# Re-laying the self-attention stages of a three-part decoder layer on eight cores: load order, casts, folded weights, maxima and the row of maxima

## Chip, cores and metric

The kernel runs on the 8 cores of one Trainium2 chip; each core takes 4 of the 32 batch elements and the cores don't talk to each other. The metric is device time in microseconds of the slowest core. Before the change it is 163.85 us, the median of 3 runs (163.25 to 164.33).

## What is computed

For x of 32 x 56 x 128 and a context of 32 x 1500 x 96, in float32:

```python
x = layernorm(x + self_attention(x))        # causal, 16 heads of 8, 4 key groups, then @ Wp.T + bp
x = layernorm(x + cross_attention(x, ctx))  # 8 heads of 64, softmax over 1500 context rows
x = layernorm(x + moe(x))                   # 8 experts, top 2 by softmax gate, and one shared expert
```

## The kernel before

Each core holds 4 batch elements as 2 pairs of 112 rows (PT = 112). The order of the work is one list of items that `schedule()` writes (L61); every engine walks the same list and issues the items that it has a stage for, so the list sets the order on each engine, and semaphores tie the engines together. Nothing is reordered at run time: an engine that waits for an item holds back all its later ones. SyncE (SP) issues loads: first a fixed series (L409 to L422), then reloads of `ct_raw`, `v_raw` and `w_raw` as their buffers come free, again in the order of the list.

The stages up to the first `("scores", 0, 0)` are the prologue. For pair 0, in order of dependence:

- `fill` (L687): matmuls of zeros that keep TensorE busy. `S0k`, `S0q` (L462, L453): keys, values and queries from `xt` and `sw`. Each high part is taken by ScalarE (`k_hi`, `q_hm`), the rest by VectorE (`k_s`, four 32-row pieces, `v_s`, `q_s`).
- `S1` (L471): scores for the row maxima, one matmul of the mask and one of the keys in each of four steps; VectorE reduces each to `m_pl` (L857). `S2` turns the maxima, `S3` forms the scores again, ScalarE takes exp into `p_s` (L726), `S4` sums over keys, `O` turns back, VectorE divides (`rl_s`, `o_s`).
- `S5`, `S6`, `stats1`, `x1`: projection, residual, mean and variance (`mv`, L882); POOL makes `rstd` with two instructions (L1044, L1046), VectorE `x_ln` (L886).
- `S7`, `S8`: `x_ln` is turned, and `qk_prod` (the folded query and key weights) takes it to the queries `xq_hi` (ScalarE) and `xq_lo` (VectorE, L898).
- `max` (L598): 12 matmuls of 500 context columns with 112 queries, each reduced by VectorE (L904) out of one of two PSUM banks; then `negm` (L907), and `mrow` (L544) turns its 4 columns into one row that ScalarE copies into row 96 of `xq_hi` (L751).

`prod_qk` and `prod_vo` (L579, L588) form the folded weights from `wqk_f` and `wvo_f`, in two halves each, and ScalarE copies them out. Pair 1 has the same stages, spread between the maxima of pair 0 and over the loop below.

`ct`, `v` and `w` split what was loaded into a high and a low part: ScalarE copies the high part (L708), POOL subtracts (L1064 for `ct_lo`, L1070 for `v_lo`, L1076 for the 9 pieces `gu_lo`, `wd_hl` of the expert weights). The item `("v", 0, 0)` waits for `v_ld`, the load of `v_raw` (L399, 125 partitions); `w_raw` has two buffers.

The loop then runs over n = 0 to 3 (batch element) and t = 0 to 11 (tiles of 125 context rows): `scores`, exp twice on ScalarE (`p_hi`, `p_whole`), VectorE `p_lo` (L912), and `sums` into `ps_u`; the maxima of element n + 1 and the splits of later loads lie between. After it come the experts: `gu`, `hid`, `turn`, `split`, `down`, and the last norm.

VectorE starts with 4 memsets and 3 casts of masks (L1016 to L1024), ScalarE's queue issues `cst` and then the query part of `sw` (L822, L823), and SP's series begins:

```python
sp.dma_start(xt[:, :], x_t).then_inc(xt_ld, 16)
sp.dma_start(sw[:, Q_COLS:], s_w[:, Q_COLS:]).then_inc(swk_ld, 16)
sp.dma_start(wqk_f, x_wqk).then_inc(wqk_ld, 16)
load_ct(0, 0)
```

Of the kernel before, what the change touches and what calls it, by code (L numbers as in the profile page):

```python
# [57 lines left out]
CONST_COLS = 128 + 3 + 2 * PT + EX


def schedule():  # L61
# [18 lines left out]
    groups("S1", 0, 0, 1, 2, 3)  # L80
    add(("fill", 3, 0), ("ct", 0, 0), ("S2", 0), ("S0k", 1), ("S3", 0, 0), ("S3", 0, 1), ("S0q", 1), ("S3", 0, 2),
        ("S3", 0, 3))
    groups("S1", 1, 0, 1)
# [1 line left out]
    add(("S1", 1, 2), ("fill", 2, 0), ("O", 0), ("S1", 1, 3), ("S5", 0), ("S6", 0), ("stats1", 0), ("S2", 1),
        ("prod_qk", 1), ("x1", 0), ("fill", 3, 0), ("S7", 0), ("S8", 0, 0), ("xq_lo", 0, 0), ("S8", 0, 1),
        ("xq_lo", 0, 1), ("w", 0), ("ct", 0, 1))

    between = {0: [("S3", 1, 0), ("ct", 0, 2)], 1: [("S3", 1, 1)], 2: [("prod_vo", 0)], 3: [("S3", 1, 2), ("v", 0, 0)],
               4: [("w", 1), ("S3", 1, 3)], 5: [("prod_vo", 1)], 6: [("S4", 1, 0), ("S4", 1, 1), ("S4", 1, 2), ("S4", 1, 3)],  # L90
               7: [("v", 0, 1)], 8: [("O", 1), ("w", 2)], 9: [("ct", 1, 0)], 10: [("w", 3)], 11: [("v", 0, 2), ("fill", 2, 2)]}
    for k in range(MAXES):
# [89 lines left out]
def bass_decoder_layer(nc, x_t, x_n, ctx_n, ctx_t, s_w, s_wp_t, s_bias, x_wqk, x_wvo, gate_w, w_all, consts, out):  # L182
    with ExitStack() as ctx:
# [255 lines left out]
        def _(pe):  # L439
# [139 lines left out]
            def prod_qk(item, half):  # L579
                if half == 0:  # L580
                    pe.wait_ge(wqk_ld, 16)
                for k in range(XH // 2):
                    h = half * XH // 2 + k
                    q, kk = wqk_f[:, h * C:(h + 1) * C], wqk_f[:, XH * C + h * CX:XH * C + (h + 1) * CX]
                    ins = mm(ps_b[0][:, half, k * CX:(k + 1) * CX], q, kk, start=True, stop=True)
                ins.then_inc(prod_full, 1)

            def prod_vo(item, half):  # L588
                if half == 0:
# [1 line left out]
                pe.wait_ge(qk_set, half + 1)
                for k in range(XH // 2):
                    h = half * XH // 2 + k
                    v, o = wvo_f[:, h * CX:(h + 1) * CX], wvo_f[:, XH * CX + h * C:XH * CX + (h + 1) * C]
                    ins = mm(ps_b[0][0:CX, half, k * C:(k + 1) * C], v, o, start=True, stop=True)
                ins.then_inc(prod_full, 1)
# [568 lines left out]
```

## Time and profile before

| what | value |
|---|---|
| median of 3 runs | 163.85 us |
| the profiled execution, its own time | 162.68 us |
| its span on the slowest core (core 3) | 160.9 us |
| spans of the 8 cores | 158.5 to 160.9 us |
| TensorE busy | 141.2 us (88%) |
| VectorE, ScalarE, POOL busy | 111.9 (70%), 89.3 (56%), 61.6 us (38%) |

The span is from the first to the last instruction of one core; the time of the execution is 1.78 us longer. All times below are of core 3 in this execution, counted from the start of its span, unless another core is named.

### The profile page before, as it was taken

The numbers are of one execution on the slowest core, as the hardware profiler recorded it, in microseconds if no ns is written. First come the engines' busy times: TensorE is split into PE (matmuls) and PEld (weight loads), VectorE is DVE, ScalarE is ACT, GpSimd is POOL, SyncE is SP. The second block draws the span as 40 slices with busy tenths as digits, with TensorE's granted clock in tenths as the row PEclk, the third lists the DMA queues.
The fourth block names the chain that finished last, engine by engine and source line by source line (L and its number), as shares of the span: only waits on it lengthen the run. The fifth ranks groups of instructions, "written<-read, shape, count | busy, mean of one in ns | idle before, by whom it ended". The sixth has DMA issues, their size and how long they took to land.

```text
span 160.9 us, 2253 instructions; the slowest of 8 cores (158.5 to 160.9 us)
## 1 busy us (share of the span) xinstructions
PE 141.2 (88%) x759; PEld 105.3 (65%) x759; DVE 111.9 (70%) x231; ACT 89.3 (56%) x157; POOL 61.6 (38%) x68
## 2 busy tenths in 40 slices
PE   6698888897897799998899999999799997999960
PEld 2174636663564587886678878798587775867840
DVE  6457564768189948389997898749747597788552
ACT  3031521885597067879587776676758723444420
POOL 7014003499989421754573802623460001401001
PEclk9999999999999789999999999999999999999998
DMA  6899620055565601310430001300000000000000
GB/s 117 187 222 231 162 78 0 0 144 145 147 112 182 194 5 48 94 52 4 110 128 2 0 0 17 130 0 0 0 4 0 0 0 2 0 2 4 14 0 14
DMA packets 4819, 10.26 MB, mean 64 GB/s; under 512 B 676, under 2 KB 2900, under 8 KB 4808
## 3 DMA queue, kind: packets, MB, share of 16 engines
q1 hardware_dynamic: 4520, 9.68, 23.0%
q10 hardware_dynamic: 288, 0.45, 1.5%
q8 instruction: 6, 0.10, 0.3%
q14 instruction: 5, 0.04, 0.1%
HBM read 10.01 MB, written 0.11 MB: 63 GB/s over the span
## 4 chain that ended last, share of the span: by engine, by line
PE 59%; DVE 26%; DMA 4%; issue 4%; POOL 3%; ACT 2%; POOLq 0%; SPq 0%; DVEq 0%
DVE mx L904 6%; DVE p_lo L912 6%; PE ps_a L604 6%; PE ps_u L640 5%; PE ps_u L642 4%; PE ps_u L641 4%; PE ps_b L625 4%; PE ps_b L626 4%; PE ps_b L627 4%; DMA sw<-in_s_w 4%; DVE r_ln L927 3%; PE ps_b L683 2%; PE ps_a L658 2%; PE ps_a L660 2%; PE ps_a L659 2%
## 5 line engine op out<-in xcount | busy, mean ns | idle before, releaser
L904 DVE TENSOR_REDUCE mx<-ps_a 112x1 f32<-112x500 f32 x48 | 31.1, 672 | 12.9 <-PE ps_a L604 12.7
L912 DVE TENSOR_TENSOR p_lo<-p_whole,p_hi 125x896 fp32r<-125x896 f32 x24 | 32.2, 1346 | 5.5 <-ACT p_whole L798 5.5
L796 ACT ACTIVATE p_hi<-ps_b 125x896 fp32r<-125x896 f32 x24 | 22.1, 920 | 23.3 <-PE ps_b L627 23.1
L604 PE MATMUL ps_a<-ct_hi,xq_hi 96*112 96x500 f32 x48 | 18.7, 416 | 4.1 <-DVE mx L904 3.2
L798 ACT ACTIVATE p_whole<-ps_b 125x896 f32<-125x896 f32 x24 | 21.9, 913 | 0.0
L1070 POOL TENSOR_TENSOR v_lo<-v_raw,v_hi 125x384 fp32r<-125x384 f32 x12 | 13.2, 1100 | 18.3 <-ACT v_hi L708 18.2
L1044 POOL TENSOR_TENSOR rstd<-mv,eps 112x1 f32<-112x1 f32 x6 | 3.2, 538 | 43.7 <-DVE mv L882 43.7
L640 PE MATMUL ps_u<-p_hi,v_hi 125*97 125x448 f32 x48 | 18.4, 383 | 0.2 <-DVE p_lo L912 0.2
L1064 POOL TENSOR_TENSOR ct_lo<-ct_raw,ct_hi 96x500 fp32r<-96x500 f32 x12 | 15.9, 1326 | 6.0 <-ACT ct_hi L708 6.0
L625 PE MATMUL ps_b<-xq_hi,ct_hi 97*125 97x448 f32 x48 | 18.1, 377 | 0.0
L626 PE MATMUL ps_b<-xq_lo,ct_hi 96*125 96x448 f32 x48 | 17.9, 372 | 0.0
L642 PE MATMUL ps_u<-p_hi,v_lo 125*96 125x448 f32 x48 | 17.8, 370 | 0.0
L627 PE MATMUL ps_b<-xq_hi,ct_lo 96*125 96x448 f32 x48 | 17.7, 370 | 0.0
L641 PE MATMUL ps_u<-p_lo,v_hi 125*97 125x448 f32 x48 | 17.7, 370 | 0.0
L604 PEld LDWEIGHTS ps_a<-ct_hi,xq_hi 96*112 96x112 f32 x48 | 8.2, 175 | 9.5 <-issue 7.4
L811 ACT ACTIVATE p_s<-ps_a 112x256 f32<-112x256 f32 x18 | 6.9, 385 | 12.9 <-PE ps_a L660 12.8
L1076 POOL TENSOR_TENSOR gu_lo<-w_raw,gu_hi 128x768 fp32r<-128x768 f32 x6 | 11.2, 1862 | 7.0 <-ACT gu_hi L708 7.0
L683 PE MATMUL ps_b<-wd_hl,v_hi 128*112 128x256 f32 x36 | 10.4, 341 | 0.4 <-DVE v_lo L998 0.4
L625 PEld LDWEIGHTS ps_b<-xq_hi,ct_hi 97*125 97x125 f32 x48 | 9.0, 188 | 2.5 <-ACT xq_hi L708 0.5
L993 DVE SCALAR_TENSOR_TENSOR ct_raw<-ps_a,wt,p_s 112x256 f32<-112x256 f32 x16 | 7.7, 482 | 4.2 <-ACT p_s L811 3.9
L626 PEld LDWEIGHTS ps_b<-xq_lo,ct_hi 96*125 96x125 f32 x48 | 9.2, 191 | 1.0
L627 PEld LDWEIGHTS ps_b<-xq_hi,ct_lo 96*125 96x125 f32 x48 | 9.1, 191 | 0.9
...
## 6 DMA issues: line engine op xcount, KB each, us to landing
...
p_whole<-in_x_wqk SPq DMA_DIRECT2D x1, 448.0 KB, 7.7
p_whole<-in_x_wvo SPq DMA_DIRECT2D x1, 448.0 KB, 8.3
sw<-in_s_w ACTq DMA_DIRECT2D x1, 256.0 KB, 6.1
cst<-in_consts ACTq DMA_DIRECT2D x1, 181.5 KB, 3.5
...
```

The lines of the kernel that those rows point to most:

```text
L604: mm(ps_a[k % 2][0:PT, 0:CHUNK], xq_hi[0:CX, n, r * PT:(r + 1) * PT], ct_hi[0:CX, s, chunk * CHUNK:(chunk + 1) * CHUNK], start=True, stop= ...
L625: mm(dst, ct_hi[:, s, keys], xq_hi[:, n, :], start=True, stop=False)
L626: mm(dst, ct_hi[0:CX, s, keys], xq_lo[:, n, :], start=False, stop=False)
L627: ins = mm(dst, ct_lo[:, s, keys], xq_hi[0:CX, n, :], start=False, stop=True)
L640: mm(ps_u[0:CX + 1, 0:XR], v_hi[0:KT, s, t, :], hi, start=(t == 0), stop=False, skip_group_check=True)
L641: mm(ps_u[0:CX + 1, 0:XR], v_hi[0:KT, s, t, :], lo, start=False, stop=False, skip_group_check=True)
L642: ins = mm(ps_u[0:CX, 0:XR], v_lo[0:KT, s, t, :], hi, start=False, stop=(t == NT - 1), skip_group_check=True)
L796: act_f(p_hi[use % 3][0:KT, :, :], src, ACT.Exp, scale=X_SCALE)
L798: act_f(p_raw[use % 2][0:KT, :, :], src, ACT.Exp, scale=X_SCALE).then_inc(exp_raw, 1)
L904: reduce(mx[:, r, chunk:chunk + 1], ps_a[k % 2][0:PT, 0:CHUNK], AX.X, ALU.max).then_inc(a_max, 1)
L912: tt(p_lo[use % 3][0:KT, :, :], p_raw[use % 2][0:KT, :, :], bits(p_hi[use % 3][0:KT, :, :]), ALU.subtract).then_inc(plo_set, 1)
L1064: ptt(ct_lo[:, s, cols], ct_raw[0:CX, c, :], bits(ct_hi[0:CX, s, cols]), ALU.subtract)\
```

## The change

The core of the diff; the constants that select parts of `q`, `k` (`q_part`, `k_part`, `k_ones`) move from `cst` to the end of `sw`, and the buffer of zeros `warm` becomes a part of `wd_hl`, which is written only later.

```diff
-    add(("fill", 11, 0), ("S0k", 0), ("S0q", 0), ("fill", 5, 0), ("prod_qk", 0))
+    add(("fill", 8, 0), ("S0k", 0), ("S0q", 0), ("masks",), ("fill", 5, 0), ("S1", 0, 0), ("S1", 0, 1), ("fill", 1, 0),
...
-    weights = {(0, 3): 4, (0, 9): 5, (1, 3): 6, (1, 8): 7, (2, 7): 8}
+    weights = {(0, 0): 2, (0, 5): 3, (0, 9): 4, (1, 3): 5, (1, 8): 6, (2, 3): 7, (2, 7): 8}
...
             sp.dma_start(xt[:, :], x_t).then_inc(xt_ld, 16)
-            sp.dma_start(sw[:, Q_COLS:], s_w[:, Q_COLS:]).then_inc(swk_ld, 16)
+            sp.dma_start(cst[:, :], consts).then_inc(cst_ld, 16)
             sp.dma_start(wqk_f, x_wqk).then_inc(wqk_ld, 16)
             load_ct(0, 0)
+            load_ct(0, 1)
+            load_ct(0, 2)
             sp.dma_start(xn[:, :, :], x_n.rearrange("(q p) c -> p q c", p=PT)).then_inc(xn_ld, 16)
...
             sp.dma_start(wvo_f, x_wvo).then_inc(wvo_ld, 16)
-            load_ct(0, 1)
-            load_ct(0, 2)
             load_v(0)
...
                 bank = take(item)
+                pe.wait_ge(masks_set, 4)
                 pe.wait_ge(negm_set, n + 1)
                 for r in range(ROWS):
-                    ins = mm(bank[CX:CX + 1, r * PT:(r + 1) * PT], negm[:, r:r + 1], ident[0:PT, 0:PT],
+                    ins = mm(bank[0:CX + 1, r * PT:(r + 1) * PT], negm[:, r:r + CX + 1], ident_r[:, :],
                              start=True, stop=True)
...
+            def prod_qk(item, quarter):
+                if quarter == 0:
+                    pe.wait_ge(wqk_ld, 16)
+                for h in (2 * quarter, 2 * quarter + 1):
...
-                chunk, r, s = k // ROWS, k % ROWS, n % 2
-                pe.wait_ge(xq_hi_set, 2 * (n // 2 + 1))
+                (r, chunk), s = max_of(n, k), n % 2
+                pe.wait_ge(xq_hi_set, 1 if n == 0 and k < 6 else 2 * (n // 2 + 1))
...
+            def masks(item):
+                act.wait_ge(cst_ld, 16)
+                copy(ident_b[:, :], ident[:, 0:PT]).then_inc(masks_set, 1)
+                for m in range(2):
+                    copy(mask_b[:, m, :, :], over(cst[0:PT, None, 128 + m * PT:128 + (m + 1) * PT], [PT, SJ, PT]))\
+                        .then_inc(masks_set, 1)
+                copy(ident_r[:, :], ident[0:PT, 0:PT]).then_inc(masks_set, 1)
...
-            act.dma_start(cst[:, :], consts).then_inc(cst_ld, 16)
+            act.dma_start(sw[:, Q_COLS:], s_w[:, Q_COLS:]).then_inc(swk_ld, 16)
             act.dma_start(sw[:, 0:Q_COLS], s_w[:, 0:Q_COLS]).then_inc(sw_ld, 16)
```

`max_of` takes the first six maxima of element 0 from the first half of its queries, so that they need only the first `S8`. `ident_r` and `negm` are fp32r now; the 97 columns of `negm` that each matmul of `mrow` loads are zeros except the last. The 4 memsets of VectorE go to POOL, behind its own 12 (one of them new, for `negm`); the 3 casts of masks go to ScalarE with the new one of `ident_r`. ScalarE's copies of the folded weights get names of their own, `qk_out` and `vo_out`.

On TensorE, from the first instruction of the kernel to the first two steps of `S1`, this stood before (`sw` holds the weights, `p_whole` the raw folded weights `wqk_f`, `side` and `ps_u` are PSUM banks):

```order
L692 MATMUL ps_a<-warm 128x512 x11
L468 MATMUL side<-xt,sw 128x112
L469 MATMUL side<-sw,xt 112x32
L458 MATMUL ps_u<-xt,sw 128x112 x4
L692 MATMUL ps_a<-warm 128x512 x5
L585 MATMUL ps_b<-p_whole 128x96 x4
L476 MATMUL side<-mask_b,ident_b 112x448
L478 MATMUL side<-k_s,q_s 112x448
```

And this stands there now:

```order
L704 MATMUL ps_a<-wd_hl 128x512 x8
L474 MATMUL side<-xt,sw 128x112
L475 MATMUL side<-sw,xt 112x32
L464 MATMUL ps_u<-xt,sw 128x112 x4
L704 MATMUL ps_a<-wd_hl 128x512 x5
L482 MATMUL side<-mask_b,ident_b 112x448
L484 MATMUL side<-k_s,q_s 112x448
```

Three fills and the first half of `prod_qk` are gone from this place; the half now stands behind the fourth step of `S1`.

On POOL, from the residual of pair 0 to the first norm and on to that of pair 1 (`rstd` is written twice for each norm), this stood before:

```order
L1052 TENSOR_TENSOR x_rows<-xn,bias 112x128
L1044 TENSOR_TENSOR rstd<-mv,eps 112x1
L1046 TENSOR_TENSOR rstd<-rstd,nhalf 112x1
L1059 TENSOR_TENSOR x_rows<-x_ln,bias 112x128
L1076 TENSOR_TENSOR gu_lo<-w_raw,gu_hi 128x768
L1079 TENSOR_TENSOR gw_lo<-gw,gw_hi 128x8
L1064 TENSOR_TENSOR ct_lo<-ct_raw,ct_hi 96x500 x2
L1070 TENSOR_TENSOR v_lo<-v_raw,v_hi 125x384
L1076 TENSOR_TENSOR gu_lo<-w_raw,gu_hi 128x768
```

And this stands there now:

```order
L1068 TENSOR_TENSOR x_rows<-xn,bias 112x128
L1080 TENSOR_TENSOR ct_lo<-ct_raw,ct_hi 96x500
L1086 TENSOR_TENSOR v_lo<-v_raw,v_hi 125x384
L1060 TENSOR_TENSOR rstd<-mv,eps 112x1
L1062 TENSOR_TENSOR rstd<-rstd,nhalf 112x1
L1075 TENSOR_TENSOR x_rows<-x_ln,bias 112x128
L1092 TENSOR_TENSOR gu_lo<-w_raw,gu_hi 128x768
L1095 TENSOR_TENSOR gw_lo<-gw,gw_hi 128x8
L1086 TENSOR_TENSOR v_lo<-v_raw,v_hi 125x384 x2
L1092 TENSOR_TENSOR gu_lo<-w_raw,gu_hi 128x768
```

The third `ct_lo` and the first `v_lo` have moved from behind the norm of pair 0 to ahead of it.

On POOL again, around the norm of pair 1, which falls into the loop of element 0, this stood before:

```order
L1076 TENSOR_TENSOR gu_lo<-w_raw,gu_hi 128x768
L1070 TENSOR_TENSOR v_lo<-v_raw,v_hi 125x384
L1064 TENSOR_TENSOR ct_lo<-ct_raw,ct_hi 96x500
L1044 TENSOR_TENSOR rstd<-mv,eps 112x1
L1046 TENSOR_TENSOR rstd<-rstd,nhalf 112x1
L1064 TENSOR_TENSOR ct_lo<-ct_raw,ct_hi 96x500
L1076 TENSOR_TENSOR gu_lo<-w_raw,gu_hi 128x768
L1059 TENSOR_TENSOR x_rows<-x_ln,bias 112x128
```

And this stands there now:

```order
L1092 TENSOR_TENSOR gu_lo<-w_raw,gu_hi 128x768
L1060 TENSOR_TENSOR rstd<-mv,eps 112x1
L1062 TENSOR_TENSOR rstd<-rstd,nhalf 112x1
L1080 TENSOR_TENSOR ct_lo<-ct_raw,ct_hi 96x500
L1075 TENSOR_TENSOR x_rows<-x_ln,bias 112x128
L1092 TENSOR_TENSOR gu_lo<-w_raw,gu_hi 128x768
```

The piece of expert weights that stood between the norm and `x_rows` stands behind `x_rows` now, and the one ahead of the norm is the third of nine, where it was the fourth.

## Rows read from the trace of the kernel before

**Rows 1.** The chain of waits in order of time: start us, us, what.

```profile
1.20 6.42 DMA sw<-in_s_w
...
7.75 0.45 PE side L468 x2
...
25.20 0.20 POOL rstd L1044
...
40.77 0.18 DVE negm L907
...
41.08 0.93 PE ps_u L549 x8
...
42.76 0.46 PE ps_b L625
```

**Rows 2.** DMA issues by line: KB each, us from issue to landing.

```profile
p_whole<-in_x_wqk SPq DMA_DIRECT2D x1, 448.0 KB, 7.7
...
sw<-in_s_w ACTq DMA_DIRECT2D x1, 256.0 KB, 6.1
...
gw<-in_gate_w SPq DMA_DIRECT2D x1, 4.0 KB, 13.7
```

**Rows 3.** Timeline from 0 to 12 us: start, us, engine, line, operation.

```profile
1.16 0.45 ACTq L823 DMA_DIRECT2D sw<-in_s_w  x1
...
1.32 4.87 PE L692 MATMUL ps_a<-warm 128*128 128x512 bf16 x11 [1.32 <-POOL warm L1033]
...
7.44 0.36 SPq L420 DMA_DIRECT2D gw<-in_gate_w  x1
...
8.16 1.12 PE L458 MATMUL ps_u<-xt,sw 128*128 128x112 f32 x8
...
10.49 0.68 DVE L842 SCALAR_TENSOR_TENSOR q_s<-q_hm,cst,ps_u 128x448 fp32r<-128x448 f32 x1
...
11.36 0.40 PE L476 MATMUL side<-mask_b,ident_b 112*112 112x448 bf16 x1
```

**Rows 4.** One window: PE, PEld, DVE, ACT, POOL busy (x), PEclk, DMA share, GB/s.

```profile
21.00:22.00 1.00, 1.00 (x7) 0.54 (x7) 0.49 (x1) 0.55 (x1) 0.00 (x0) 1.00 0.31 123
```

**Rows 5.** The tile v_raw: duration ns min/median/max, first and last start us, forms.

```profile
L708 ACT ACTIVATE v_hi<-v_raw x12: 507/524/567, 33.8 to 115.1; 125x384 fp32r<-125x384 f32 x12
L1070 POOL TENSOR_TENSOR v_lo<-v_raw,v_hi x12: 927/940/1710, 34.9 to 115.8; 125x384 fp32r<-125x384 f32 x12
```

**Rows 6.** Timeline, VectorE from 28 to 34 us.

```profile
29.71 0.62 DVE L898 TENSOR_TENSOR xq_lo<-side,xq_hi 96x448 fp32r<-96x448 f32 x1
...
30.25 1.99 DVE L904 TENSOR_REDUCE mx<-ps_a 112x1 f32<-112x500 f32 x3
...
33.01 1.99 DVE L904 TENSOR_REDUCE mx<-ps_a 112x1 f32<-112x500 f32 x3 [0.77 <-PE ps_a L604]
```

**Rows 7.** Timeline, TensorE near 145 us: an fp32r matmul of 128 columns, twice.

```profile
145.43 0.22 PE L684 MATMUL ps_b<-wd_hl,v_lo 128*112 128x128 f32 x1
...
145.65 0.22 PE L684 MATMUL ps_b<-wd_hl,v_lo 128*112 128x128 f32 x1
```

**Rows 8.** Timeline of the loop of element 0: VectorE and POOL.

```profile
46.79 1.08 DVE L912 TENSOR_TENSOR p_lo<-p_whole,p_hi 125x896 fp32r<-125x896 f32 x1
...
49.50 3.01 DVE L912 TENSOR_TENSOR p_lo<-p_whole,p_hi 125x896 fp32r<-125x896 f32 x1
...
49.72 1.84 POOL L1076 TENSOR_TENSOR gu_lo<-w_raw,gu_hi 128x768 fp32r<-128x768 f32 x1
```

**Rows 9.** Core 0, timeline: `mrow` of elements 0 and 1.

```profile
40.26 0.93 PE L549 MATMUL ps_u<-cst,negm 112*1 112x112 f32 x8 [0.61 <-DVE negm L907]
...
60.03 0.93 PE L549 MATMUL side<-cst,negm 112*1 112x112 f32 x8
```

**Rows 10.** Core 3, timeline: `mrow` of element 1.

```profile
62.38 0.93 PE L549 MATMUL side<-cst,negm 112*1 112x112 f32 x8
```

**Rows 11.** Core 7: the DMA issue of gw, us to landing.

```profile
gw<-in_gate_w SPq DMA_DIRECT2D x1, 4.0 KB, 15.0
```

More of the change, by code:

```diff
@@ L75, in groups @@
         add(*((name, p, g) for g in gs))
-    add(("fill", 11, 0), ("S0k", 0), ("S0q", 0), ("fill", 5, 0), ("prod_qk", 0))
[L80 to L83, printed above, removed]
-    groups("S4", 0, 0, 1, 2, 3)
[L85 to L92, printed above, removed]
+    add(("fill", 8, 0), ("S0k", 0), ("S0q", 0), ("masks",), ("fill", 5, 0), ("S1", 0, 0), ("S1", 0, 1), ("fill", 1, 0),
+        ("S1", 0, 2), ("S1", 0, 3), ("ct", 0, 0), ("prod_qk", 0), ("prod_qk", 1), ("qk_out", 0), ("S2", 0), ("ct", 0, 1),
+        ("S0k", 1), ("S3", 0, 0), ("S3", 0, 1), ("prod_qk", 2), ("S3", 0, 2), ("prod_qk", 3), ("S3", 0, 3), ("S0q", 1))
+    groups("S4", 0, 0, 1, 2, 3)
+    add(("qk_out", 1), ("ct", 0, 2), ("fill", 2, 0), ("O", 0), ("S1", 1, 0), ("S5", 0), ("v", 0, 0), ("S6", 0),
+        ("stats1", 0), ("S1", 1, 1), ("prod_vo", 0), ("prod_vo", 1), ("vo_out", 0), ("prod_vo", 2), ("prod_vo", 3),
+        ("x1", 0), ("S7", 0), ("vo_out", 1), ("S1", 1, 2), ("S1", 1, 3), ("S8", 0, 0), ("S2", 1), ("max", 0, 0), ("max", 0, 1),
+        ("S8", 0, 1), ("w", 0))
+    between = {2: [("S3", 1, 0)], 3: [("S3", 1, 1), ("xq_lo", 0, 0)], 4: [("v", 0, 1), ("S3", 1, 2)],
+               5: [("S3", 1, 3), ("xq_lo", 0, 1)], 6: [("v", 0, 2)], 7: [("S4", 1, 0), ("S4", 1, 1), ("S4", 1, 2), ("S4", 1, 3)],
+               8: [("w", 1)], 9: [("O", 1), ("ct", 1, 0)], 10: [("ct", 1, 1)], 11: [("fill", 2, 2)]}
+    for k in range(2, MAXES):
         add(("max", 0, k), *between.get(k, ()))
@@ L204, in bass_decoder_layer @@
         ident = cst[:, 0:128]
-        q_part, k_part, k_ones = (cst[:, 128 + n:129 + n] for n in range(3))
-        iota8 = cst[0:PT, 131 + 2 * PT:139 + 2 * PT]
+        iota8 = cst[0:PT, 128 + 2 * PT:136 + 2 * PT]
         ident_b = sb("ident_b", [128, PT], BF16)
@@ L217, in bass_decoder_layer @@
         wk_pad = sw[:, Q_COLS:Q_COLS + 128]
-        wv = sw[:, Q_COLS + 128:]
+        wv = sw[:, Q_COLS + 128:SW_COLS - 3]
+        q_part, k_part, k_ones = (sw[:, SW_COLS - 3 + n:SW_COLS - 2 + n] for n in range(3))
         swp = sb("swp", [128, C])
@@ L229, in bass_decoder_layer @@
         w_raw = sb("w_raw", [128, 2, W_PIECE])
+        warm = bits(wd_hl[:, 0, :, :].rearrange("p k c -> p (k c)")).bitcast(BF16)
         xt = sb("xt", [128, PAIRS * PT])
@@ L533, in S8 @@
             def S8(item, p, half):
-                if p == 0 and half == 0:
-                    pe.wait_ge(qk_set, 2)
+                if p == 0:
+                    pe.wait_ge(qk_set, half + 1)
                 bank = take(item, half == 0)
@@ L577, in logits, with prod_vo @@
                 give(item, mm(bank, x[1], gw_hl[0][:, :], start=False, stop=True))
-            def prod_qk(item, half):
-                if half == 0:
+            def prod_qk(item, quarter):
+                if quarter == 0:
                     pe.wait_ge(wqk_ld, 16)
[L582 to L589, printed above, removed]
-                    pe.wait_ge(wvo_ld, 16)
[L591 to L596, printed above, removed]
+                for h in (2 * quarter, 2 * quarter + 1):
+                    q, kk, k = wqk_f[:, h * C:(h + 1) * C], wqk_f[:, XH * C + h * CX:XH * C + (h + 1) * CX], h % 4
+                    ins = mm(ps_b[0][:, quarter // 2, k * CX:(k + 1) * CX], q, kk, start=True, stop=True)
+                if quarter % 2:
+                    ins.then_inc(prod_full, 1)
+            def prod_vo(item, quarter):
+                if quarter == 0:
+                    pe.wait_ge(wvo_ld, 16)
+                if quarter % 2 == 0:
+                    pe.wait_ge(qk_set, quarter // 2 + 1)
+                for h in (2 * quarter, 2 * quarter + 1):
+                    v, o, k = wvo_f[:, h * CX:(h + 1) * CX], wvo_f[:, XH * CX + h * C:XH * CX + (h + 1) * C], h % 4
+                    ins = mm(ps_b[0][0:CX, quarter // 2, k * C:(k + 1) * C], v, o, start=True, stop=True)
+                if quarter % 2:
+                    ins.then_inc(prod_full, 1)
             def maxima(item, n, k):
-                chunk, r, s = k // ROWS, k % ROWS, n % 2
-                pe.wait_ge(xq_hi_set, 2 * (n // 2 + 1))
+                (r, chunk), s = max_of(n, k), n % 2
+                pe.wait_ge(xq_hi_set, 1 if n == 0 and k < 6 else 2 * (n // 2 + 1))
                 pe.wait_ge(cthi_set, CHUNKS * n + chunk + 1)
@@ L757, in X2T, with qk_out @@
                 copy(x2t[0][:, p * PT:(p + 1) * PT], bank_of(item)[:, 0:PT]).then_inc(x2t_hi_set, 1)
-            def prod_qk(item, half):
+            def qk_out(item, half):
                 act.wait_ge(prod_full, half + 1)
@@ L762, in prod_qk, with vo_out @@
                      ps_b[0][:, half, 0:XH // 2 * CX]).then_inc(qk_set, 1)
-            def prod_vo(item, half):
+            def vo_out(item, half):
                 act.wait_ge(prod_full, half + 3)
@@ L1015, in _ @@
                       "split": split_hid, "out": last, "put": put}
-            for s in range(2):
-                nc.vector.memset(bits(ct_hi[CX:CX + 1, s, :]), 1.0).then_inc(rows_set, 1)
-            nc.vector.memset(vo_prod[CX:CX + 1, :, 0:C], 0.0).then_inc(rows_set, 1)
-            nc.vector.memset(vo_prod[CX:CX + 1, :, C:C + 1], 1.0).then_inc(rows_set, 1)
-            dve.wait_ge(cst_ld, 16)
-            cp(ident_b[:, :], ident[:, 0:PT]).then_inc(masks_set, 1)
-            for m in range(2):
-                cp(mask_b[:, m, :, :], over(cst[0:PT, None, 131 + m * PT:131 + (m + 1) * PT], [PT, SJ, PT]))\
-                    .then_inc(masks_set, 1)
+            dve.wait_ge(swk_ld, 16)
             dve.wait_ge(filled, FILLS)
@@ L1117, in self_weights @@
         k[:, :, r * SD:(r + 1) * SD] = keys
-    return np.concatenate([q.reshape(C, -1), k.reshape(C, -1), wv.transpose(2, 0, 1).reshape(C, -1)], axis=1)
+    row = np.arange(128) % 32
+    parts = np.zeros((C, 3), np.float32)
+    parts[:, 0] = np.where((row >= SD) & (row < 2 * SD), -1.0, 0.0)
+    parts[:, 1] = np.where((row >= 2 * SD) & (row < 3 * SD), -1.0, 0.0) + np.where(row == MAX_ROW, 1.0, 0.0)
+    parts[:, 2] = np.where(row == MAX_ROW, 1.0, 0.0)
+    return np.concatenate([q.reshape(C, -1), k.reshape(C, -1), wv.transpose(2, 0, 1).reshape(C, -1), parts], axis=1)
 def kernel(**inputs):
```

49 lines of the change are left out of this document (28 added, 21 removed).

## The prediction

> **What bounds the kernel now.** I read four views. The chain of waits in order of time comes first, because the change lies almost wholly before the first `scores`, which starts at 42.76 [rows 1]: a quarter of the span, and what follows it depends on it. In that chain the reader sees a first stretch that waits for a load (sw, until 7.62), then one long string of short steps, stage behind stage, with the norm of pair 0 at 25.20, the end of the maxima (`negm`) at 40.77 and the turned row (`mrow`, 0.93) [rows 1]. No engine is full there; what counts is which step stands in front of which. The second view, DMA issues with their landings, and the third, the timeline of the first 12 us, show when each stage can start at all [rows 2, 3]. The fourth, the loop of element 0, shows VectorE beside POOL [rows 8].
>
> **Terms.** A is the start of the first step of `S1` (now 11.36 [rows 3]), V the landing of the first load of `v_raw`, R the start of POOL's `rstd` for pair 0 (now 25.20), Z the first `scores` (now 42.76) [rows 1].
>
> **From the start to A.** Now TensorE does 11 fills (4.87, or 0.44 each, from 1.32), then waits until 7.75 for sw, and `q_s` ends at 10.49 + 0.68 = 11.17 [rows 1, 3]. On this core the half of `prod_qk` ahead of `S1` costs only 11.36 - 11.17 = 0.2, though it waits for `wqk`, which lands 7.7 after its issue [rows 2]. After the change 8 fills end at 1.32 + 8 x 0.44 = 4.9, the small part of sw is first on ScalarE's queue, and the query part follows it. From `S0k` to `q_s` it is 11.17 - 7.75 = 3.4, so A is at least 4.9 + 3.4 = 8.3; if no load came earlier than now, 11.2. The query part lands at 1.16 + 6.1 = 7.3 with 181.5 KB of `cst` ahead of it, that is 437.5 KB in 6.1 us or 72 KB/us; with 100 KB less ahead it is 1.4 earlier, 5.9. `q_s` ends 11.17 - 8.16 = 3.0 after the start of `S0q` [rows 2, 3], so I take A = 8.9.
>
> The four casts on ScalarE lie beside `k_s` and `q_s` on VectorE; without that cover A is up to 0.8 later. The memsets on POOL lie in its idle time before the residual, and only Z asks for them: nothing. `xn`, `bias2` and `swp` are now behind two more pieces of `ct_raw` (375 KB); `S6` needs them only near 20 us: nothing.
>
> **From A to R.** Now R - A = 25.20 - 11.36 = 13.8 [rows 1, 3]. Query matmuls and two steps of `S1` of pair 1 leave the space between `S3` and `S4`, two quarters of `prod_qk` come there and lie behind ScalarE's exp. I count 0.7 less (bounds 0 and 1.0): by this R would be 8.9 + 13.1 = 22.0.
>
> But here the change adds a wait. `("v", 0, 0)` stood among the maxima, where `v_raw` had long landed; now it stands behind `S5`. ScalarE there waits for `v_ld`, with `vo_out`, `x1t` and `xq_hi` queued behind, and POOL has `v_lo` ahead of `rstd`, for which VectorE's `x_ln` and then `S7` wait. When does V come? The trace has no landing for the first `v_raw` by itself, but `gw` is issued right behind it on the same queue, at 7.44, and lands 13.7 later, at 21.1 [rows 2, 3]; bounds for V are 18 and 21.1. Between 21 and 22 us the DMA engines are still 0.31 busy [rows 4], a thin tail rather than a full queue, so I take the upper end, 21.1. The Trainium skill, "DMA: Bandwidth & Descriptors", section "Why a DMA increments its semaphore by 16 and not by 1", says that a load is spread over the largest number of engines, at most 16, that divides its outer dimension; `v_raw` has 125 partitions, so it would run on 5 of 16, and 5/16 is 0.31: by that rule, which the row fits, the tail is `v_raw` itself.
>
> The bytes ahead of it in the queues are the same as before, so V does not move. Behind V come `v_hi` (0.52), `v_lo` (0.94) [rows 5] and two handovers of some 0.05: R = 21.1 + 1.55 = 22.65, against 22.0 without it. The change gains 25.2 - 22.65 = 2.55 up to here, and a faster start no longer helps: A may be as late as 9.5.
>
> **From R to Z.** Now 42.76 - 25.20 = 17.55 [rows 1].
> - The maxima: from the first to `negm` now 40.77 - 30.25 = 10.5, with stalls such as the 0.77 for TensorE, which has `prod_vo` in between [rows 1, 6]. Afterwards `prod_vo` is gone from there; 12 maxima at 1.99 / 3 = 0.66, two `xq_lo` at 0.62 that now lie inside, and 0.55 of `rl_s` and `o_s` make 9.7: 0.8 less (bounds 0 and 1.5).
> - Before the first maximum: two `xq_lo` leave (1.25), two steps of `S1` and `S2` of pair 1 come in ahead of it (some 0.8): 0.45 less.
> - `mrow`: eight passes in 0.93 [rows 1] become four fp32r matmuls of 112 columns. The nearest row: an fp32r matmul of 256 and one of 128 columns together take 145.65 - 145.43 = 0.22 [rows 7], so four take at most 0.45: 0.45 less (bounds 0 and 0.5).
>
> Sum 1.7, so Z = 22.65 + 15.85 = 38.5, which is 4.25 earlier.
>
> **The loops.** Three more `mrow` save 0.45 each; I count two, as the third stands behind a wait of VectorE: 0.9. Two pieces of expert weights (w 2 and 3) move from the prologue into the loops, one more ends up in the loop of element 2. In the loop of element 0 the piece that stood before `x_rows` goes behind it. What such a piece can cost is seen at 49.50: `p_lo` takes 3.01 there, against 1.08 at 46.79, until POOL's `gu_lo` (49.72, 1.84) has ended: 1.93 lost [rows 8]. That place loses its `gu_lo`. TensorE's own work covers most of it, so I count a third, 0.6 (bounds 0 and 1.93). The piece that comes into the loop of element 2 I price at 0.5 (bounds 0 and 1.93). The Trainium skill, "SBUF — State Buffer", section "SBUF: two separate sides", speaks against this part: a VectorE operation with two SBUF inputs and a GpSimd one that reads SBUF share a port pair under an exclusive lock, held for the whole instruction. The 3.01 fits it; by the rule each moved piece may stop a `p_lo`, which is the slower case below.
>
> Sum of the loops: 0.9 + 0.6 - 0.5 = 1.0 less.
>
> **The sum.** 4.25 + 1.0 = 5.2 less. The profiled execution took 162.68, its span 160.9, so 157.5 for it; the median of the runs shown is 1.17 above it: 163.85 - 5.2 = 158.7.
>
> **Rivals.**
> - The load of `v_raw` does not bind. For: it may have landed before `gw`, by up to 3 us. Against: the DMA tail [rows 4]. Then R = 22.0 and the time is 0.65 less, 158.0; with the outer bounds of the maxima (0.7 more) and of the loop's stall (1.3 more) it would be 156.0.
> - The load binds harder and the gain stops within 1%. For: core 7 has 15.0 from issue to landing of `gw` [rows 11], 1.3 more than core 3, and the slowest core counts. TensorE then has little to do before `S7`, and its clock can fall to the lower of its two levels, 1.2 GHz; core 3's loop of element 0 shows a price for that and the stall together: 62.38 - 41.08 = 21.3 from `mrow` to `mrow` against 60.03 - 40.26 = 19.77 on core 0 [rows 1, 9, 10], 1.55. Without the 0.6 of the loop: 158.7 + 1.3 + 1.55 + 0.6 = 162.1. Against: every core starts from a load that is late now.
> - Slower: POOL's moved pieces stop VectorE. Three pieces (two in element 0, one in element 2) catch a `p_lo` each at 1.93, 5.8 in place of the 0.1 gained net in the loops, and one fall of the clock adds 1.55: 158.7 + 0.1 + 5.8 + 1.55 = 166.1. It decides from when these losses exceed 5.2. Against: VectorE waits for ScalarE or TensorE in much of the loop, and the worst meeting is taken away.
> - The change doesn't do what it says: the order of instructions shows the moves, so only a late `cst` (second on SP now) could hold `S1`. It lies where sw landed at 7.62 [rows 1] and the casts take 0.8, so 8.5, before A. I give this nothing of its own.
>
> **How the numbers follow.** Forecast 0.64, no binding load 0.18, within 1% 0.14, slower 0.04. About 1% (1.6 us) is what a measurement of this kernel can tell from no change. Faster by more: 0.64 + 0.18 = 0.82; same 0.14; slower 0.04. The range goes from 156.5, short of the best bounds, to 162.0, where the second rival stands; it leaves out some 0.2.
>
> **What would show it.** Right: `v_hi` on ScalarE starts near 21 to 22 us with an idle stretch ended by the DMA of `v_raw`; `rstd` follows about 1.55 behind the landing; the first `scores` stands near 38.5; `mrow` takes about 0.5; the second `p_lo` of the loop near 1.1 to 1.4. Wrong: `v_hi` with no wait for a DMA (first rival); a stretch at the lower granted clock after 20 us or `rstd` past 24 (second); several `p_lo` of 2 us and more beside `gu_lo` in element 0 and `wd_hl` in element 2 (third). A start of `S1` past 9.5 would mean that the loads of sw didn't come forward.

## The result and the profile after

The changed kernel takes 156.85 us in the median of 4 runs (155.87 to 157.9), the kernel before 163.55 beside it (162.66 to 164.33): a ratio of 0.9608, 95% interval 0.9551 to 0.9666, or 6.4 us less. Here and below, a ratio, and in the experiments a median, counts only the runs in the faster of the two states that executions show (here 156.85 against 163.25). The forecast was 5.2 less, 158.7, in a range of 156.5 to 162.0. The total lies in the range, 0.35 above its lower end, but not by the terms of the sum: that it fits owes something to luck, as one part of the sum fell short and another gave more. On the slowest core of each profiled execution (core 3 before, 162.68; core 7 after, 157.02):

| stretch | before | forecast | after | mean of 8 cores, before to after |
|---|---|---|---|---|
| start to first `S1` (A) | 11.36 | 8.9 | 11.78 | 10.67 to 9.90 |
| A to `rstd` (R) | 13.84 | 13.75 | 14.56 | 13.95 to 14.35 |
| R to first `scores` (Z) | 17.55 | 15.85 | 15.16 | 17.76 to 15.17 |
| Z to the end of the span | 118.1 | 117.1 | 113.7 | 116.9 to 113.8 |

The first two stretches were to give 2.55; from core 3 to core 7 they cost 1.14 (`rstd` at 25.20, then 26.34), and in the mean of the cores they gave 0.37. The last was to give 1.0 and gave 4.4. The first lines of the page after:

```profile
span 155.2 us, 2209 instructions; the slowest of 8 cores (151.6 to 155.2 us)
## 1 busy us (share of the span) xinstructions
PE 137.7 (89%) x735; PEld 104.9 (68%) x735; DVE 105.8 (68%) x224; ACT 90.5 (58%) x161; POOL 66.7 (43%) x73
```

The chain of waits of core 7, the same places as in [rows 1] (start us, us, what):

```profile
1.16 6.59 DMA sw<-in_s_w
...
7.80 2.05 PE ps_u L464 x8
9.85 2.13 PE ps_a L704 x5
11.98 0.37 PE side L482
...
40.36 0.52 PE ps_u L560 x4
40.88 0.66 PE ps_b L704 x3
41.54 0.43 PE ps_b L637
```

The chain begins with the query part of sw, landing at 1.16 + 6.59 = 7.75; the forecast had 5.9. Then come its eight matmuls and, which the forecast did not have, the 5 fills, ahead of the first `S1`. `mrow` takes 0.52 where it took 0.93. The timeline of core 7 at this place (start, us, engine, line, operation):

```profile
7.80 2.05 PE L464 MATMUL ps_u<-xt,sw 128*128 128x112 f32 x8 [2.25 <-DMA sw<-in_s_w]
9.64 2.34 PE L704 MATMUL ps_a<-wd_hl 128*128 128x512 bf16 x5
10.46 0.68 DVE L862 SCALAR_TENSOR_TENSOR q_s<-q_hm,sw,ps_u 128x448 fp32r<-128x448 f32 x1 [2.75 <-ACT q_hm L720]
11.78 0.58 PE L482 MATMUL side<-mask_b,ident_b 112*112 112x448 bf16 x1
...
20.19 1.04 PE L464 MATMUL ps_b<-xt,sw 128*128 128x112 f32 x8
```

TensorE waits 2.25 for the load. The eight query matmuls then take 2.05, where the same eight of pair 1 take 1.04 at 20.19: by these durations TensorE runs at 1.2 GHz, the lower of its two levels, although the clock column of the windows reads 1.00 there. The fills, 2.34 long, end at 11.98, 0.84 behind `q_s` (11.14). On core 1 the query part lands at 1.16 + 4.2:

```profile
5.37 1.89 PE L464 MATMUL ps_u<-xt,sw 128*128 128x112 f32 x8
7.10 1.24 PE L704 MATMUL ps_a<-wd_hl 128*128 128x512 bf16 x5
7.88 0.68 DVE L862 SCALAR_TENSOR_TENSOR q_s<-q_hm,sw,ps_u 128x448 fp32r<-128x448 f32 x1 [0.16 <-ACT q_hm L720]
8.64 0.37 PE L482 MATMUL side<-mask_b,ident_b 112*112 112x448 bf16 x1 [0.30 <-DVE q_s L862]
```

Here the fills end before `q_s`, and A is 8.64. Core 5 is a third case: its load lands late, at 7.25, but the query matmuls take 1.15, and the granted clock falls behind them. Its window (columns as in [rows 4]: the third number from the right is the granted clock):

```profile
10.00:12.00 2.00, 2.00 (x8) 1.21 (x6) 1.04 (x2) 0.84 (x3) 0.00 (x0) 0.50 1.23 246
```

There A is 9.85, and A to R takes 14.69, against 13.99 on cores 1 and 4. So the same order of loads gives A = 8.3 to 11.8, and the core with the latest landing sets the time. Behind `rstd` all cores run in step: R to Z takes 15.16 to 15.19, `mrow` of element 0 to that of element 1 17.50 to 17.52, Z to the end 113.7 to 113.9.

What became of the wait for `v_raw`: ScalarE's timeline on core 7, then on core 6.

```profile
24.59 0.26 ACT L720 ACTIVATE o_t<-side 128x112 f32<-128x112 f32 x1 [0.97 <-PE side L530]
24.75 0.52 ACT L720 ACTIVATE v_hi<-v_raw 125x384 fp32r<-125x384 f32 x1
```

```profile
20.59 0.26 ACT L720 ACTIVATE o_t<-side 128x112 f32<-128x112 f32 x1 [0.98 <-PE side L530]
21.22 0.53 ACT L720 ACTIVATE v_hi<-v_raw 125x384 fp32r<-125x384 f32 x1 [0.37 <-DMA v_raw<-in_ctx_n]
```

Only core 6, the earliest, waits for the load, until 21.22 (V was put at 21.1). On the other seven `v_hi` follows `o_t` at once: the load does not bind, since the stages ahead of it are themselves late.

The loop of element 0 on core 7, the rows that answer to [rows 8], and `mrow` at its end:

```profile
48.25 1.21 DVE L932 TENSOR_TENSOR p_lo<-p_whole,p_hi 125x896 fp32r<-125x896 f32 x1
48.47 1.31 POOL L1075 TENSOR_TENSOR x_rows<-x_ln,bias 112x128 f32<-112x128 f32 x1
49.80 1.84 POOL L1092 TENSOR_TENSOR gu_lo<-w_raw,gu_hi 128x768 fp32r<-128x768 f32 x1
...
57.86 0.48 PE L560 MATMUL side<-ident_r,negm 112*97 112x112 f32 x4
```

The second `p_lo` takes 1.21 in place of 3.01. From the first `scores` to this `mrow` it was 60.03 - 41.95 = 18.08 before on core 0, a core whose clock stayed up [rows 9], and is 57.86 - 41.50 = 16.36: 1.72 less, nearly the whole 1.80 of that stall, where a third was counted. Core 3 had paid another 1.5 for its clock [rows 9, 10]. On core 0 the whole of Z to the end goes from 116.6 to 113.8: 1.72 here, 0.57 in element 1, nothing in element 2 (19.22 and 19.27), 0.6 from the last `mrow` to the end.

### The profile page after: what moved, and what is told of

Read it like the earlier page. It is cut to its first block, busy times and chain, and to the rows that moved or that the text cites. A ratio compares the mean times of both kernels' runs of the same rounds, so it can differ in the third digit from the quotient of the medians.

```text
span 155.2 us, 2209 instructions; the slowest of 8 cores (151.6 to 155.2 us)
## 1 busy us (share of the span) xinstructions
PE 137.7 (89%) x735; PEld 104.9 (68%) x735; DVE 105.8 (68%) x224; ACT 90.5 (58%) x161; POOL 66.7 (43%) x73
## 4 chain that ended last, share of the span: by engine, by line
PE 60%; DVE 23%; DMA 4%; issue 4%; POOL 3%; ACT 3%; POOLq 0%; ACTq 0%; DVEq 0%
DVE mx L924 6%; PE ps_a L616 6%; PE ps_u L652 5%; PE ps_u L654 5%; PE ps_u L653 5%; DVE p_lo L932 4%; DMA sw<-in_s_w 4%; PE ps_b L637 4%; PE ps_b L638 4%; PE ps_b L639 4%; DVE r_ln L947 3%; PE ps_b L695 2%; PE ps_a L670 2%; PE ps_a L672 2%; PE ps_a L671 2%
## 5 line engine op out<-in xcount | busy, mean ns | idle before, releaser
L932 DVE TENSOR_TENSOR p_lo<-p_whole,p_hi 125x896 fp32r<-125x896 f32 x24 | 31.0, 1295 | 5.2 <-ACT p_whole L818 5.2
L816 ACT ACTIVATE p_hi<-ps_b 125x896 fp32r<-125x896 f32 x24 | 22.1, 920 | 18.6 <-PE ps_b L639 18.4
L1080 POOL TENSOR_TENSOR ct_lo<-ct_raw,ct_hi 96x500 fp32r<-96x500 f32 x12 | 15.8, 1322 | 9.6 <-ACT ct_hi L720 9.6
L637 PE MATMUL ps_b<-xq_hi,ct_hi 97*125 97x448 f32 x48 | 17.9, 373 | 0.0
L653 PE MATMUL ps_u<-p_lo,v_hi 125*97 125x448 f32 x48 | 17.5, 365 | 0.0
L639 PE MATMUL ps_b<-xq_hi,ct_lo 96*125 96x448 f32 x48 | 17.5, 365 | 0.0
L1092 POOL TENSOR_TENSOR wd_hl<-w_raw,wd_hl 128x768 fp32r<-128x768 f32 x3 | 7.8, 2608 | 7.7 <-ACT wd_hl L720 7.7
```

Of the source, the lines that this page charges most:

```text
L637: mm(dst, ct_hi[:, s, keys], xq_hi[:, n, :], start=True, stop=False)
L639: ins = mm(dst, ct_lo[:, s, keys], xq_hi[0:CX, n, :], start=False, stop=True)
L653: mm(ps_u[0:CX + 1, 0:XR], v_hi[0:KT, s, t, :], lo, start=False, stop=False, skip_group_check=True)
L816: act_f(p_hi[use % 3][0:KT, :, :], src, ACT.Exp, scale=X_SCALE)
L932: tt(p_lo[use % 3][0:KT, :, :], p_raw[use % 2][0:KT, :, :], bits(p_hi[use % 3][0:KT, :, :]), ALU.subtract).then_inc(plo_set, 1)
L1092: ptt(lo, w_source(i), bits(hi), ALU.subtract).then_inc(w_pool, 1)
```

## Experiments

Each is the changed kernel with one edit unless it says otherwise. The start varies from execution to execution, so stretches behind `S1` decide more sharply than the median.

**One piece of weights put back.**

```diff
-    weights = {(0, 0): 2, (0, 5): 3, (0, 9): 4,
+    weights = {(0, 0): 2, (0, 3): 3, (0, 9): 4,
```

> The changed kernel with one entry of the table of expert weights put back: piece 3 at (0, 3) instead of (0, 5), so that POOL's gu_lo is again ahead of x_rows and meets the second p_lo of the loop of element 0. Theory A (the whole stall reaches the end): that p_lo takes about 3.0 us in place of 1.21, mrow of element 0 to mrow of element 1 goes from 17.51 to about 19.3, and the time is 1.7 longer, about 158.6. Theory B (as the forecast priced it, a third reaches the end): p_lo again 3.0, but mrow to mrow only about 18.1, time about 157.4. Theory C (the loop gained for another reason): no p_lo of 3 us and no change.

159.38 us (158.71 to 159.92). The timeline of core 0, VectorE and POOL, and the windows around and behind it (columns as above):

```profile
44.42 3.01 DVE L932 TENSOR_TENSOR p_lo<-p_whole,p_hi 125x896 fp32r<-125x896 f32 x1
44.64 1.84 POOL L1092 TENSOR_TENSOR gu_lo<-w_raw,gu_hi 128x768 fp32r<-128x768 f32 x1
```

```profile
46.00:48.00 2.00, 0.96 (x5) 0.54 (x3) 2.00 (x3) 0.41 (x1) 2.00 (x3) 1.00 0.52 110
...
50.00:52.00 2.00, 2.00 (x12) 1.89 (x11) 0.92 (x1) 1.42 (x2) 0.00 (x0) 0.54 0.33 90
52.00:54.00 2.00, 2.00 (x8) 1.52 (x7) 1.26 (x2) 1.24 (x3) 0.68 (x1) 0.61 0.00 0
```

The stall of 3.01 is back, and `mrow` to `mrow` goes from 17.5 to 20.7 on seven cores (21.1 on core 3, where `p_lo` takes 3.42), 3.2 more: the whole stall of 1.8, and 1.4 beyond it. While VectorE is held, TensorE is busy for only 0.96 of 2 us; then its granted clock falls, in these windows of core 0 to 0.54 and 0.61, and it falls on all 8 cores. Theory A holds and was still too small.

**The kernel before with the fp32r `mrow` alone.**

```diff
-        negm = sb("negm", [PT, ROWS])
+        negm = sb("negm", [PT, CX + ROWS], F32R)
+        ident_r = sb("ident_r", [PT, PT], F32R)
...
-                    ins = mm(bank[CX:CX + 1, r * PT:(r + 1) * PT], negm[:, r:r + 1], ident[0:PT, 0:PT],
+                    ins = mm(bank[0:CX + 1, r * PT:(r + 1) * PT], negm[:, r:r + CX + 1], ident_r[:, :],
```

> The kernel before with the fp32r row of maxima alone (negm and ident_r in fp32r, zeros ahead of negm, the cast of ident_r on VectorE). Theory A: mrow takes 0.5 instead of 0.93 in all four places and all of it is on the path, so 4 x 0.45 = 1.8 less, about 161.8. Theory B (the forecast): 3 of the 4 count, 1.35 less, 162.2. Theory C: only the first one, ahead of the loop, counts, 0.45 less, 163.1.

162.44 to 164.51 us, against 160.38 to 163.8 for the kernel before beside it: the times do not decide, and in the profiled execution (164.51) core 6 started its first `S1` at 14.61. By stretches, against the profile before: R to Z 17.4 to 17.9 (before 17.5 to 18.4), loop of element 1 some 0.35 less on most cores, element 2 nothing, from the last `mrow` to the end 0.6 less; so 1.1 behind Z, and nothing ahead of it. The timeline of core 0 shows why:

```profile
39.64 0.52 PE L551 MATMUL ps_u<-ident_r,negm 112*97 112x112 f32 x4 [0.61 <-DVE negm L909]
39.78 0.84 ACT L710 ACTIVATE gu_hi<-w_raw 128x768 fp32r<-128x768 f32 x1 [2.32 <-DMA w_raw<-in_w_all]
...
40.53 0.51 ACT L710 ACTIVATE v_hi<-v_raw 125x384 fp32r<-125x384 f32 x1
...
41.06 0.54 ACT L710 ACTIVATE xq_hi<-ps_u 1x448 fp32r<-1x448 f32 x1
```

The row is ready at 40.16, but ScalarE has `gu_hi` and `v_hi` queued ahead of its copy (41.06), behind a late `w_raw`. In the changed kernel they are gone from there. None of the three theories is met: of the four places the first and the third gain nothing by themselves, the second 0.35 and the fourth 0.6.

**Expert pieces back ahead of the loop.**

```diff
-    weights = {(0, 0): 2, (0, 5): 3, (0, 9): 4, (1, 3): 5, (1, 8): 6, (2, 3): 7, (2, 7): 8}
+    weights = {(0, 5): 4, (0, 9): 5, (1, 3): 6, (1, 8): 7, (2, 7): 8}
```

(pieces 1, 2 and 3 stand behind `max` 4, 8 and 10 again)

> The changed kernel with expert pieces 1, 2 and 3 back at their places ahead of the loop (pieces 4 and 5 at (0, 5) and (0, 9), the rest as before the change). Theory A (the two pieces among the last maxima held ScalarE, and so its copy of the row of maxima, and POOL): from mrow to the first scores it is 1.14 now and becomes about 1.7, and from the first maximum to negm 9.2 becomes 9.5 to 10.5; the loop of element 0 gains at most 0.3 as one piece leaves it, element 2 gains the 0.5 that a piece costs there. Time 0.5 to 1.5 longer. Theory B (fp32r mrow and prod_vo account for the whole gain ahead of the loop): 15.16 from rstd to scores stays within 0.2, time up to 0.5 shorter.

159.94 us. R to Z is 15.8 to 16.1 on seven cores and 16.76 on core 7, against 15.17: on core 0 0.43 between the first maximum and `negm` (9.61) and 0.46 between `mrow` and `scores` (38.45 to 40.05). The loop of element 0 took 19.1 to 19.2 on three cores whose clock fell in it, 17.5 to 18.6 on the others. Element 2 stays at 19.2 with one piece less: the piece priced at 0.5 costs nothing there. Theory A for the prologue; but it gave 0.5 to 1.5 more, and the time is 3.1 more. The clock's price in element 0 on three cores, and 1.6 from R to Z on core 7, whose load also came latest, were not in it.

**`prod_vo` back among the maxima.**

```diff
-        ("stats1", 0), ("S1", 1, 1), ("prod_vo", 0), ("prod_vo", 1), ("vo_out", 0), ("prod_vo", 2), ("prod_vo", 3),
+        ("stats1", 0), ("S1", 1, 1),
...
-    between = {2: [("S3", 1, 0)],
+    between = {2: [("S3", 1, 0), ("prod_vo", 0), ("prod_vo", 1), ("vo_out", 0)],
```

(quarters 2 and 3 stand behind `max` 5)

> The changed kernel with prod_vo and its copies back among the maxima of pair 0. Theory A (TensorE's 16 matmuls there made VectorE's maxima wait): from the first maximum to negm it is 9.18 now and becomes 9.7 to 10.1, and from rstd to the first scores 15.17 becomes 15.5 to 16.1; S7 does not come earlier, as it waits for x_ln. Time 0.5 to 1 longer. Theory B (the maxima are bound by VectorE alone): 9.18 stays within 0.1, as does the time.

159.96 us, 3.6 more than the changed kernel beside it (156.39). VectorE's timeline on core 2:

```profile
26.58 1.98 DVE L924 TENSOR_REDUCE mx<-ps_a 112x1 f32<-112x500 f32 x3
...
29.72 0.68 DVE L924 TENSOR_REDUCE mx<-ps_a 112x1 f32<-112x500 f32 x1 [1.16 <-PE ps_a L616]
...
37.36 0.17 DVE L927 TENSOR_REDUCE negm<-mx 112x4 fp32r<-112x12 f32 x1
```

From the first maximum to `negm` it is 10.78 (11.1 on core 3) instead of 9.2, with the wait of 1.16 for TensorE that [rows 6] showed as 0.77. On five cores the first maximum itself came 0.7 to 1.4 later behind `rstd`. Core 0 is one of them; its windows:

```profile
22.00:24.00 2.00, 0.37 (x2) 0.00 (x0) 1.49 (x5) 0.00 (x0) 1.62 (x3) 1.00 0.53 162
24.00:26.00 2.00, 1.64 (x5) 1.36 (x6) 0.65 (x2) 0.26 (x1) 0.45 (x1) 0.57 0.00 0
```

Without `prod_vo` behind `stats1` TensorE is busy for 0.37 of 2 us, and its clock falls to 0.57 right after. R to Z is 16.75 to 18.2. Theory A, and dearer than it said: a part of the price is the clock, which falls like this on those five cores.

**The old order of loads.**

```diff
-            sp.dma_start(cst[:, :], consts).then_inc(cst_ld, 16)
+            sp.dma_start(sw[:, Q_COLS:], s_w[:, Q_COLS:]).then_inc(swk_ld, 16)
...
-            act.dma_start(sw[:, Q_COLS:], s_w[:, Q_COLS:]).then_inc(swk_ld, 16)
+            act.dma_start(cst[:, :], consts).then_inc(cst_ld, 16)
```

(and `ct_raw` pieces 1 and 2 behind `wvo_f`)

> The changed kernel with the order of loads of before (cst first on ScalarE's queue, the small part of sw second on SP, ct pieces 1 and 2 behind wvo). Theory A (the order on one queue does not set when the query part lands, as all that is in flight shares the engines): it lands at 5.8 to 7.6 on the cores, as in both kernels, and the time is within 1 us of 156.85. Theory B (the forecast): it lands 1.4 later than with the new order, the first S1 starts over 1 us later on the slowest core, and the time is about 158 or more.

157.61 us (157.16 to 158.13). The query part lands 3.4 to 6.6 after its issue, with the new order 4.2 to 6.6: not later, although 100 KB more stand ahead of it. What the old order delays is the small part of sw (3.5 to 6.9 instead of 2.5 to 3.5), so that `S0k` starts at 4.9 to 8.25 instead of 4.7, and the two pieces of `ct_raw`: for the first of them ScalarE waits 1.9 and 2.7 on cores 1 and 3, and A to R takes 17.8 and 17.4 there. Theory A for the query part; theory B's later `S1` on the slowest core is there too (13.0), but from the small part. The 0.8 in the median is no more than runs of one kernel differ by.

**SP waits for the small part of sw before it issues `wqk_f`.**

```diff
+            sp.wait_ge(swk_ld, 16)
             sp.dma_start(wqk_f, x_wqk).then_inc(wqk_ld, 16)
```

> The changed kernel with one wait added on SP: the loads from wqk on are issued only when the small part of sw has landed. Theory A (the query part of sw is late because it shares the DMA engines with wqk and ct): with only xt, cst and sw in flight it lands near 5.5 on every core instead of 5.4 to 7.8, the first step of S1 starts at 8.3 to 8.9 on every core instead of 8.3 to 11.8, and the slowest core ends some 2.5 earlier, about 154.3, less up to 1 if wqk or v_raw then come late. Theory B (the cores share the memory, and some get less of it whatever this core has in flight): the landings still spread over 2 us and the time stays within 0.7 of 156.85.

155.81 us (154.96 to 156.8). On seven cores the query matmuls start at 5.4 to 6.1 and `S1` at 8.45 to 9.96; on core 1 the query part still lands at 8.3. On core 6 later stages pay (A to R 15.5, R to Z 16.7). So theory A on most cores, and on one not: neither is shown.

**Four more fills between the key and the query matmuls.**

```diff
-    add(("fill", 8, 0), ("S0k", 0), ("S0q", 0),
+    add(("fill", 8, 0), ("S0k", 0), ("fill", 4, 0), ("S0q", 0),
```

> The changed kernel with 4 more fills on TensorE between the key and the query matmuls of pair 0. Theory A (on the cores that wait for the query part, TensorE runs its query matmuls and the 5 fills behind them at the lower of its two levels, 2.05 and 2.34 us in place of 1.15 and 1.24, and the fills then hold S1): on a core where the query part lands after 7 us, q_s is reached 0.9 earlier after the landing and S1 follows q_s at once; a core where it lands at 5.4 loses up to 1.5, as the fills end near 7.1. The slowest core gains about 1 (155.9). Theory B (the level does not follow from the idle time): the same durations, time the same or up to 0.5 longer.

156.34 us. Core 1, where the load comes latest:

```profile
5.37 1.20 PE L704 MATMUL ps_a<-wd_hl 128*128 128x512 bf16 x4
...
7.97 1.15 PE L464 MATMUL ps_u<-xt,sw 128*128 128x112 f32 x8 [1.41 <-DMA sw<-in_s_w]
8.95 1.24 PE L704 MATMUL ps_a<-wd_hl 128*128 128x512 bf16 x5
...
10.49 0.37 PE L482 MATMUL side<-mask_b,ident_b 112*112 112x448 bf16 x1 [0.29 <-DVE q_s L862]
```

`S1` follows 2.4 to 2.5 after the start of the query matmuls on every core, instead of 2.6 to 4.0, and A to R is 13.99 to 14.01 on all eight instead of 13.98 to 14.7. So theory A's mechanism is shown: with TensorE kept busy, the wait adds nothing beyond itself, and A to R no longer differs between the cores. What it does not explain is why in the changed kernel cores 3 and 5 wait 1.64 and 1.74 and still run the query matmuls in 1.15. In the median the gain (0.5) is not told from none.

**Quarters 2 and 3 of `prod_qk` out of `S3`.**

```diff
-        ("S0k", 1), ("S3", 0, 0), ("S3", 0, 1), ("prod_qk", 2), ("S3", 0, 2), ("prod_qk", 3), ("S3", 0, 3), ("S0q", 1))
+        ("S0k", 1), ("S3", 0, 0), ("S3", 0, 1), ("S0q", 1), ("S3", 0, 2), ("S3", 0, 3))
...
-    add(("qk_out", 1), ("ct", 0, 2), ("fill", 2, 0), ("O", 0), ("S1", 1, 0), ("S5", 0), ("v", 0, 0), ("S6", 0),
+    add(("ct", 0, 2), ("prod_qk", 2), ("O", 0), ("prod_qk", 3), ("S1", 1, 0), ("S5", 0), ("v", 0, 0), ("qk_out", 1), ("S6", 0),
```

> The changed kernel with quarters 2 and 3 of prod_qk taken from between the steps of S3 (one takes the place of fill 2 ahead of O, one stands behind O), and the query matmuls of pair 1 back between the second and third S3. Theory A (these quarters and the query matmuls behind S3 hold S4 back): from the first S1 to rstd it is 14.0 now on cores whose clock is up, and becomes about 13.2, 0.8 less on every core, time some 0.8 less (156.0). Theory B (ScalarE's exp bounds S3 to S4 anyway): 14.0 stays within 0.2, and so does the time.

156.34 us. A to R is 13.42 to 13.45 on three cores with the load in hand, 0.57 less; on four it is 13.7 to 14.0, since ScalarE now waits for the load of `v_raw` there (`v_hi` at 20.4 to 22.0, `rstd` 1.48 to 1.49 behind it); on core 5 it is 14.1. So 0.6 of the 0.8, and only where the load is in time; in the median the gain is not told from none. The edit moves two things, the quarters and the query matmuls of pair 1, and does not separate them. That the quarters do not hide behind the exp is seen on core 1 of the changed kernel, where the third exp waits 0.55 for TensorE (the fourth 0.60):

```profile
15.53 0.55 ACT L738 ACTIVATE p_s<-ps_u 112x448 f32<-112x448 f32 x1 [0.55 <-PE ps_u L503]
```

**The item `("v", 0, 0)` among the maxima again.**

> The changed kernel with the item (v, 0, 0) put back among the maxima, so that ScalarE and POOL meet the first load of v_raw late. Theory A (the first rival of the prediction: the load does not bind, as the stages ahead of it are themselves late): the time stays within 0.5 of 156.85; only a core whose first S1 starts before 8.4 gains, some 0.4. Theory B (the forecast: V + 1.55 sets rstd): rstd comes 0.5 or more earlier on most cores.

157.34 us (156.6 to 157.62); A to R 13.97 to 14.7 as before, R to Z 15.28, 0.11 more. Theory A.

**The changed kernel unaltered, and two combinations, side by side.** The first joins the four fills and the moved quarters; the second has 2 fills, the moved quarters, SP's wait, and `("v", 0, 0)` among the maxima.

> The changed kernel once more, unaltered, as the measure for the runs beside it: 156.85 within 0.7. On every core 15.16 to 15.2 from rstd to the first scores, 17.5 from mrow of element 0 to that of element 1, 113.8 from the first scores to the end; only the start of the first S1 (8.3 to 12) and what hangs on it differ from core to core and from execution to execution.

> The changed kernel with the 4 fills between the key and the query matmuls and with the quarters of prod_qk moved out of S3. If the two effects add up (fills: on the slowest core S1 comes 2.5 after the landing of the query part instead of 3.3 to 4.0; quarters: 13.4 from S1 to rstd instead of 14.0 to 14.7), the slowest core ends 1.3 to 2 earlier than that of the changed kernel, about 155.2. If the load of v_raw takes over (V + 1.55 sets rstd on most cores), only 0.7 to 1, about 156.

> As the run before, but with 2 fills instead of 4, with SP waiting for the small part of sw ahead of wqk, and with the item (v, 0, 0) among the maxima. If the query part then lands near 5.5 on nearly all cores and no later load takes over: S1 at 8.5 to 9, 13.4 to rstd, and the slowest core ends 2 to 3 earlier than that of the changed kernel, about 154.3. If one core's landing stays late as it did with that wait alone, or w_raw or wqk come late instead: 155.5 to 156.5.

Against the same runs of the kernel before (162.62): the changed kernel 156.39, ratio 0.9609 (0.9561 to 0.9657); the first combination 155.38, 0.9552 (0.9494 to 0.9609); the second 154.74, 0.9482 (0.9427 to 0.9537). In the first the load of `v_raw` binds on some cores again (A to R 13.4 to 14.3). The second beats both kernels: its six runs (153.32 to 155.12) all lie below those of the changed kernel (155.95 to 156.93). With it A to R is 13.41 to 13.47 on all cores, and A is 8.1 to 9.1 on seven; core 5 still gets its query part at 8.02 and sets the time.

## Why the prediction was right in its range and wrong in its terms

- **A = 8.9: wrong, the step that failed first.** A was past 9.5 on five cores of eight, the prediction's own sign that the loads of sw did not come forward. The landing of the query part was worked out from the bytes ahead of it on its own queue. With the old order of loads it landed no later. The Trainium skill, "DMA: Bandwidth & Descriptors", section "Queues, rings and completion order", says that each DMA engine goes round between the queues it has work for. By that rule SP's loads delay the query part as well as those ahead of it on ScalarE's queue, so that moving 100 KB from one queue to the other need not help; the runs agree with it, but that it is the cause is not shown. What makes one core 2 us later than another stays open: the latest is core 7 in both profiled executions of the changed kernel, and core 0, 1, 2 or 5 in most others. With `wqk_f` held back the part landed by 6.1 on seven cores of eight; in the profiled execution without that wait it was three.
- **The price of that wait was missing.** On late cores TensorE's lower level and the 5 fills cost up to 1.5 more ahead of `S1`; the run with four more fills shows it.
- **A to R, 0.7 less: wrong.** It became 0.1 to 0.8 more. 0.1 is what cores at the upper level show (13.85 to 13.99). Up to 0.7 is the lower level behind the late start; it is gone with four more fills. Two quarters of `prod_qk` between the steps of `S3` do not lie behind ScalarE's exp, which waits for TensorE there, and the query matmuls of pair 1 did not leave the space ahead of `S4`: they moved from between the second and third `S3` to behind the fourth. With both taken back 0.57 comes back; what each is worth was not measured.
- **The wait for `v_raw`: V right, its weight wrong.** 21.22 where it binds, against 21.1, but it binds on one core of eight. The outcome is the first rival's, not its reason: the load was no earlier, the stages ahead of it were later. Where these were made shorter, the load bound again on four cores of eight.
- **R to Z, 1.7 less: mechanism right, a size off.** 2.39. Ahead of the first maximum 0.52 (0.45 forecast), the maxima 1.34 (0.8), `mrow` to `scores` 0.53 (0.45). The maxima owe it to `prod_vo`, put too low (1.6 when put back), and to the weights (0.43), while two `xq_lo` came in; these do not add up exactly. The 0.53 needs the weights out of ScalarE's queue (0.46 is lost when they are put back), while the forecast gave it to `mrow` alone.
- **The loops, 1.0 less: wrong in size.** `mrow` counts twice, as forecast (0.35 and 0.6 by itself; the 0.57 of element 1 holds some 0.2 that no run explains). The stall of `p_lo` counted a third; the run that restores it shows that all of it, and the clock's fall behind it, reach the end. The piece in element 2 costs nothing, not 0.5. With the fall of the clock that core 3 had before, these make the 4.4. That fall stood in core 3's rows but in no term of the sum.
- **The slower case** asked for three stalls of `p_lo`; the second one of the loop of element 0 was the one that went, and in element 2 no `p_lo` is held by the piece that came in.
